# The last part's statistics taken one copy earlier on VectorE, in the opening of a graph-attention kernel's first layer

## The chip, the cores and the metric

The kernel runs on one core of one Trainium2 chip. The metric is the device time of one execution in microseconds; the median of several runs is given. All engines of the core work side by side: TensorE (PE; its weight loads are listed as PEld), VectorE (DVE), ScalarE (ACT), GpSimd (POOL) and SyncE (SP), which issues most of the DMAs. Each engine takes its own instructions in the order in which they are written, and waits on semaphores that other engines raise.

## The reference, cut to what matters

Three graph layers on x (4096 x 256, float32) with a 0/1 adjacency matrix. The change lies in the first layer, in what comes before its large products.

```python
def reference(x, adj, L0_gnn_W, L0_gnn_a, L0_gnn_wtrans, L1_gnn_W_stack):
    h = jnp.maximum(_layernorm(x, axis=-1), 0.0)
    x = x + _L0_gnn_ref(h, adj, L0_gnn_W, L0_gnn_a, L0_gnn_wtrans)
    h = jnp.maximum(_layernorm(x, axis=-1), 0.0)
    x = x + _L1_gnn_ref(h, adj, L1_gnn_W_stack)
    return x

def _L0_gnn_ref(inp, adj, W, a, wtrans):
    h = inp @ W
    Wh1 = h @ a[:F_out, :]
    Wh2 = h @ a[F_out:, :]
    e = jax.nn.leaky_relu(Wh1 + Wh2.T, ALPHA)
    mask = adj > 0
    attention = jax.nn.softmax(jnp.where(mask, e, NEG_INF), axis=1)
    negative_attention = -jax.nn.softmax(jnp.where(mask, -e, NEG_INF), axis=1)
    ...
    return jax.nn.elu(new_h_prime)
```

## The kernel before, in words

The program has three stages one behind the other, each with an opening of its own: `first_block` (the layer above) and twice `attention_layer`. Between the opening of `first_block` and its main part all engines meet at a barrier (L293), so the main part starts when the last engine has finished the opening. Everything later follows from that start; only the first four blocks of the adjacency matrix are fetched ahead of it.

The opening (names that begin with `l0a`) turns 4096 rows of x into the two vectors Wh1 and Wh2 of the layer. The rows are held as 32 tiles of 128 rows, and worked on in 8 groups of 4 tiles, numbered 0 to 7. For the layer norm the groups are joined into 4 parts: part 0 is group 0, part 1 groups 1 and 2, part 2 groups 3 and 4, part 3 groups 5, 6 and 7. The order of the work on each engine is written out by hand.

- **VectorE.** `take_statistics(k)` takes, for part k, one bn_stats per tile (L118) and joins the halves in nine small instructions (L169 to L180). `norm.affine(dve, parts[k], k)` (L143, L145) waits for ScalarE's square root and makes the scale and the shift of each row. `copy_turned(g)` (L365) copies the second half of group g's turned rows out of PSUM. `take_r(g)` (L373, four instructions) takes group g's result into `r_quad`.
- **ScalarE.** For each part k in turn: the square root of the variance (`norm.deviation`, L138), and then for each group of that part the scaling of its 4 tiles (`normalise`, L150), the first half of the copy of the group before (`copy_turned`, L340) and the high part of the group's rows (`high_rows`, L335). The square root of part 3 so stands behind the work on group 4, the last of part 2.
- **TensorE.** For each group: 8 transposes (`turn_group`, L445), and for the group before it 16 matmuls with a single column (L456) and 4 of 512 columns (L462; both in `r_of_group`). The order is transposes of group g, then L456 and L462 of group g-1. L456 needs both halves of the copy of that group, L462 also that `take_r` of the group two before is done. The transposes of group g write to the PSUM buffer of group g-2, and so wait for the copies of g-2.
- **GpSimd** makes the low parts of the rows (L317), behind `high_rows`.

```python
                    for k in range(PARTS):
                        norm.deviation(act, parts[k], k)
                        act.wait_ge(norm.affine_step, 2 * k + 2)
                        for g in range(parts[k].start // TURNS, parts[k].stop // TURNS):
                            normalise(g)
                            if g >= 1:
                                copy_turned(g - 1)
                            high_rows(g)
```

Of the kernel before, what the change touches and what calls it, by code (L numbers as in the profile page):

```python
# [45 lines left out]
def wait(eng, sem, count):  # L46

    if not isinstance(count, int) or count > 0:
        eng.wait_ge(sem, count)
# [159 lines left out]
def first_block(nc, ident_r, x, adj_quads, W, a, wtrans, x1_dram, x1_norm, early, opening):  # L209
# [16 lines left out]
    with ExitStack() as ctx:  # L226
# [17 lines left out]
        with ExitStack() as inner:  # L244
            mem = Memory(nc, inner, "l0a")
            norm_psum = mem.psum("norm_psum", [P, BANK])
            norm = BankedLayerNorm(mem, T, D, norm_psum)
# [22 lines left out]
            parts = [slice(start * TURNS, end * TURNS) for start, end in zip([0] + ends, ends)]  # L270
# [22 lines left out]
            with nc.Block() as block:  # L293
                @block.sync
                def _(sp):
                    tiled = x.rearrange("(t p) d -> p t d", p=P)
                    for k, part in enumerate(parts):
                        sp.dma_start(rows[:, part, :], tiled[:, part, :]).then_inc(rows_in[k], 16)
                    for f in range(ADJ_SLOTS):
                        fetch_adj(sp, f)  # L300
# [53 lines left out]
                @block.vector  # L354
                def _(dve):
                    def take_statistics(k):
                        dve.wait_ge(rows_in[k], 16)
                        for t in range(parts[k].start, parts[k].stop):
                            norm.statistics(dve, rows[:, t, :], t)
                        norm.join(dve, parts[k], k)  # L360

                    def copy_turned(g):
                        dve.wait_ge(h_turns, g + 1)
                        wait(dve, r_ready, g - 1)
                        dve.tensor_copy(h_turned[:, g % 2, 1, :], turn_psum[:, g % 2, 1, :]  # L365
                                        ).then_inc(h_copied[1], 1)

                    def take_r(g):
                        dve.wait_ge(r_ready, g + 1)
                        by_quad = r_psum[:, g % 2, :].rearrange("p (b q c) -> p q b c", q=4, c=QUAD)  # L370
                        for q in range(4):
                            here = slice(q * QUAD, (q + 1) * QUAD)
                            last = dve.tensor_scalar(  # L373
                                r_quad[here, g * P:(g + 1) * P].rearrange("p (b c) -> p b c", c=QUAD),
                                by_quad[here, q, :, :], 1.0 / FAR, None, ALU.mult)
                        last.then_inc(r_copied, 1)

                    take_statistics(0)
                    dve.wait_ge(a_in_sem, 16)
                    dve.wait_ge(ones_made, 1)  # L380
                    norm.affine(dve, parts[0], 0)
                    for k in range(KT):
                        dve.tensor_scalar(a_wide[:, k, :], ones[:], a_in[:, KT + k:KT + k + 1],
                                          1.0, ALU.mult, ALU.mult).then_inc(a_spread, 1)
                    dve.wait_ge(w_turns, 1)
                    dve.tensor_copy(w_turned[:], turn_psum[:, 0, 0, :]).then_inc(w_copied, 1)
                    take_statistics(1)
                    norm.affine(dve, parts[1], 1)
                    dve.wait_ge(u_ready, 1)
                    dve.tensor_copy(u_s[:], u_s_psum).then_inc(u_copied, 1)  # L390
                    dve.tensor_copy(u_r[:], u_r_psum.rearrange("p (k n) -> p k n", n=P)).then_inc(u_copied, 1)
                    copy_turned(0)
                    take_statistics(2)
                    norm.affine(dve, parts[2], 2)
                    copy_turned(1)
                    copy_turned(2)
                    take_r(0)
                    take_statistics(3)
                    norm.affine(dve, parts[3], 3)
                    for g in range(3, GROUPS):  # L400
                        copy_turned(g)
                        take_r(g - 2)
                    take_r(GROUPS - 2)
                    take_r(GROUPS - 1)
                    dve.wait_ge(s_ready, 1)
                    dve.tensor_copy(s_high[:], s_rows).then_inc(s_made, 1)
                    for a in range(4):
                        spot = ident[:, a * QUAD:(a + 1) * QUAD].rearrange("p (o r) -> p o r", o=1)
                        last = dve.tensor_copy(spots[:, a, :, :], spot.to_broadcast([P, 4, QUAD]))
                    last.then_inc(s_made, 1)  # L410
                    for sign in range(2):
                        dve.tensor_reduce(own[:, sign, :], ident.rearrange("p (a r) -> p a r", r=QUAD), AX, ALU.add,
                                          negate=(sign == 1))
                    for q in range(4):
                        dve.tensor_reduce(fold[:, q, :], ident.rearrange("p (a r) -> p r a", r=QUAD), AX, ALU.add)
# [1123 lines left out]
```

## Time and profile before

| what | us |
|---|---|
| median of 3 runs | 2595.66 (2595.59 to 2595.88) |
| the profiled execution | 2592.74 |
| its span, first to last instruction | 2590.9 |
| PE busy in the span | 2492.9 (96%) |
| the opening, up to the barrier | about 56.8 |

The span is what the trace covers; 1.84 us of the profiled execution lie around it. The profiled execution is 2.92 us below the median of the runs. In the rows below, a timeline row gives the start, the duration, the engine, the line, the operation and its tiles, and in square brackets how long the engine had been idle before it and who released it. The ends of matmuls are modelled, so that TensorE's rows overlap a little; their starts are what is to be read.

### The profile page before, as it was taken

The numbers are of one execution on the slowest core, as the hardware profiler recorded it, in microseconds if no ns is written. First come the engines' busy times: TensorE is split into PE (matmuls) and PEld (weight loads), VectorE is DVE, ScalarE is ACT, GpSimd is POOL, SyncE is SP. The second block draws the span as 40 slices with busy tenths as digits, with TensorE's granted clock in tenths as the row PEclk, the third lists the DMA queues.
The fourth block names the chain that finished last, engine by engine and source line by source line (L and its number), as shares of the span: only waits on it lengthen the run. The fifth ranks groups of instructions, "written<-read, shape, count | busy, mean of one in ns | idle before, by whom it ended". The sixth has DMA issues, their size and how long they took to land. (4 is left out here: it accounts for less than half of the span.)

```text
span 2590.9 us, 47911 instructions
## 1 busy us (share of the span) xinstructions
PE 2492.9 (96%) x18492; PEld 2359.4 (91%) x18492; DVE 2189.9 (85%) x2917; ACT 1685.0 (65%) x2316; POOL 1523.2 (59%) x932
## 2 busy tenths in 40 slices
PE   6799999999999979999999999988999999999997
PEld 5688888888888869999999999988999999999997
DVE  6899999999999647888888898895888888888888
ACT  5999999999999655555555555553555555555554
POOL 4899999999999702444444444450344444444446
PEclk9899999999999989999999999999999999999999
DMA  3323323233233121333333333242233333333333
GB/s 119 109 92 92 93 93 92 92 92 93 91 92 92 46 72 52 96 97 107 92 102 103 90 104 102 90 147 78 68 105 111 100 101 111 102 99 111 102 100 105
DMA packets 100979, 248.21 MB, mean 96 GB/s; under 512 B 9360, under 2 KB 51088, under 8 KB 100752
## 3 DMA queue, kind: packets, MB, share of 16 engines
q1 hardware_dynamic: 99424, 244.35, 30.7%
q8 instruction: 147, 2.41, 0.4%
q10 hardware_dynamic: 1328, 0.79, 0.1%
q14 instruction: 80, 0.66, 0.1%
HBM read 232.52 MB, written 12.58 MB: 95 GB/s over the span
## 5 line engine op out<-in xcount | busy, mean ns | idle before, releaser
L91 PE MATMUL l0b_acc<-l_h_parts,l0b_turned_hi 128*128 128x512 f32 x1984 | 726.6, 405 | 19.6 <-POOL l0b_turned_lo L614 19.4
L614 POOL TENSOR_TENSOR l0b_turned_lo<-l0b_turned,l0b_turned_hi 128x1024 fp32r<-128x1024 f32 x256 | 614.5, 2418 | 44.2 <-ACT l0b_turned_hi L651 42.4
L92 PE MATMUL l0b_acc<-l_h_parts,l0b_turned_lo 128*128 128x256 f32 x1984 | 558.3, 281 | 0.0
L91 PEld LDWEIGHTS l0b_acc<-l_h_parts,l0b_turned_hi 128*128 128x128 f32 x1984 | 375.9, 189 | 112.6 <-POOL l0b_turned_lo L614 29.7
L92 PEld LDWEIGHTS l0b_acc<-l_h_parts,l0b_turned_lo 128*128 128x128 f32 x1984 | 374.1, 189 | 0.8
L1219 POOL TENSOR_TENSOR g0b_sum_wide<-g0b_sum_wide,g0b_slab 128x512 f32<-128x512 f32 x150 | 194.5, 1297 | 250.3 <-DVE g0b_masked_psum L1327 244.0
L1219 POOL TENSOR_TENSOR g1b_sum_wide<-g1b_sum_wide,g1b_slab 128x512 f32<-128x512 f32 x150 | 196.2, 1308 | 212.4 <-DVE g1b_masked_psum L1327 205.7
L651 ACT CAST l0b_turned_hi<-l0b_turned 128x1024 fp32r<-128x1024 f32 x256 | 267.9, 1046 | 67.0 <-PE l0b_acc L92 50.0
L80 PE MATMUL g0b_acc<-g_wh_parts,g0b_part_hi 128*128 128x256 f32 x1024 | 293.6, 287 | 6.8 <-DVE g0b_part_lo L1333 5.7
L80 PE MATMUL g1b_acc<-g_wh_parts,g1b_part_hi 128*128 128x256 f32 x1024 | 293.6, 287 | 5.6 <-DVE g1b_part_lo L1333 4.5
L80 PE MATMUL g0b_score_psum<-g0b_q_block,g_vt_hi 128*128 128x256 f32 x1024 | 290.3, 284 | 2.5 <-DVE g0b_q_block L1363 1.4
L80 PE MATMUL g1b_score_psum<-g1b_q_block,g_vt_hi 128*128 128x256 f32 x1024 | 290.2, 283 | 2.0 <-DVE g1b_q_block L1363 1.4
L81 PE MATMUL g1b_score_psum<-g1b_q_block,g_vt_hi 128*128 128x256 f32 x1024 | 289.7, 283 | 0.0
L81 PE MATMUL g0b_score_psum<-g0b_q_block,g_vt_hi 128*128 128x256 f32 x1024 | 289.7, 283 | 0.0
L82 PE MATMUL g1b_score_psum<-g1b_q_block,g_vt_lo 128*128 128x256 f32 x1024 | 289.7, 283 | 0.0
L82 PE MATMUL g0b_score_psum<-g0b_q_block,g_vt_lo 128*128 128x256 f32 x1024 | 289.7, 283 | 0.0
L81 PE MATMUL g0b_acc<-g_wh_parts,g0b_part_hi 128*128 128x256 f32 x1024 | 289.7, 283 | 0.0
L81 PE MATMUL g1b_acc<-g_wh_parts,g1b_part_hi 128*128 128x256 f32 x1024 | 289.6, 283 | 0.0
L82 PE MATMUL g0b_acc<-g_wh_parts,g0b_part_lo 128*128 128x256 f32 x1024 | 289.6, 283 | 0.0
L82 PE MATMUL g1b_acc<-g_wh_parts,g1b_part_lo 128*128 128x256 f32 x1024 | 289.6, 283 | 0.0
L1254 ACT CAST g0b_part_hi<-g0b_masked_psum 128x1024 fp32r<-128x1024 f32 x128 | 130.1, 1016 | 232.1 <-PE g0b_acc L82 125.7
L1254 ACT CAST g1b_part_hi<-g1b_masked_psum 128x1024 fp32r<-128x1024 f32 x128 | 130.1, 1016 | 232.1 <-PE g1b_acc L82 125.5
(249 smaller groups left out, 7450.6 us busy)
## 6 DMA issues: line engine op xcount, KB each, us to landing
g_adj_ring<-in_adj_blocks_dram SPq DMA_DIRECT2D x256, 512.0 KB, 3.6
l_adj_ring<-in_adj_quads_dram SPq DMA_DIRECT2D x128, 512.0 KB, 3.6
l0b_x_in<-in_x_dram SPq DMA_DIRECT2D x32, 128.0 KB, 2.4
x_rows<-l0b_x SPq DMA_DIRECT2D x32, 128.0 KB, 2.4
all_early<-x_rows SPq DMA_DIRECT2D x8, 512.0 KB, 4.3
g0b_y<-x_rows SPq DMA_DIRECT2D x16, 256.0 KB, 4.0
v_rows<-g0b_y SPq DMA_DIRECT2D x16, 256.0 KB, 4.4
all_early<-v_rows SPq DMA_DIRECT2D x8, 512.0 KB, 4.4
```

The source lines that it names most:

```text
L80: pe.matmul(out, lhs_hi, rhs_hi, start=first, stop=False)
L81: pe.matmul(out, lhs_hi, rhs_lo, start=False, stop=False)
L82: return pe.matmul(out, lhs_lo, rhs_hi, start=False, stop=last)
L91: pe.matmul(out, lhs_hi, rhs, start=first, stop=False)
L92: return pe.matmul(out[:, width:], lhs_lo, rhs[:, :width], start=False, stop=False)
L614: pool.tensor_tensor(turned_lo[:, m % PART_RING, :, :], turned[:, m % TURN_RING, :, :], turned_hi[:, m % PART_RING, :, :].bitcast(F32), AL ...
L651: act.copy(turned_hi[:, m % PART_RING, :, :], turned[:, m % TURN_RING, :, :]).then_inc(hi_ready, 1)
L1219: pool.tensor_tensor(sum_wide[:], sum_wide[:], half_of(c, e), ALU.add).then_inc(summed, 1)
L1254: act.copy(part_hi[:, c % 2, :, :], masked_psum[:]).then_inc(hi_made, 1)
```

## The change

Two lines in VectorE's list of the opening move up by two steps: the statistics of part 3 and its scale and shift now stand between the copies of groups 1 and 2, ahead of `take_r(0)` too.

```diff
                     take_statistics(2)
                     norm.affine(dve, parts[2], 2)
                     copy_turned(1)
+                    take_statistics(3)
+                    norm.affine(dve, parts[3], 3)
                     copy_turned(2)
                     take_r(0)
-                    take_statistics(3)
-                    norm.affine(dve, parts[3], 3)
                     for g in range(3, GROUPS):
                         copy_turned(g)
                         take_r(g - 2)
```

VectorE, behind the copy of group 1's turned rows (the rows of the lists are line, operation, output<-inputs, shape, and the semaphores waited for):

```order
 L145 SCALAR_TENSOR_TENSOR l0a_norm_shift<-l0a_norm_psum,l0a_norm_scale 128x8 [waits l0a_norm_affine_step]
 L365 COPY l0a_h_turned<-l0a_turn_psum 128x512 [waits l0a_h_turns]
-L365 COPY l0a_h_turned<-l0a_turn_psum 128x512 [waits l0a_r_ready,l0a_h_turns]
-L373 TENSOR_SCALAR l_r_quad<-l0a_r_psum 32x128 [waits l0a_r_ready]
-L373 TENSOR_SCALAR l_r_quad<-l0a_r_psum 32x128 x3
 L118 BN_STATS l0a_norm_stats<-l0a_rows 128x6 [waits l0a_rows_in3]
 L118 BN_STATS l0a_norm_stats<-l0a_rows 128x6 x11
```

The copy of group 2 and `take_r(0)` no longer stand between the copy of group 1 and part 3's statistics.

VectorE, where the two now stand, behind the scale and the shift of part 3, the first of which waits for ScalarE's square root (`l0a_norm_deviation_ready`):

```order
 L143 RECIPROCAL l0a_norm_scale<-l0a_norm_var 128x12 [waits l0a_norm_deviation_ready]
 L145 SCALAR_TENSOR_TENSOR l0a_norm_shift<-l0a_norm_psum,l0a_norm_scale 128x12 [waits l0a_norm_affine_step]
+L365 COPY l0a_h_turned<-l0a_turn_psum 128x512 [waits l0a_r_ready,l0a_h_turns]
+L373 TENSOR_SCALAR l_r_quad<-l0a_r_psum 32x128 [waits l0a_r_ready]
+L373 TENSOR_SCALAR l_r_quad<-l0a_r_psum 32x128 x3
 L365 COPY l0a_h_turned<-l0a_turn_psum 128x512 [waits l0a_r_ready,l0a_h_turns]
 L373 TENSOR_SCALAR l_r_quad<-l0a_r_psum 32x128 [waits l0a_r_ready]
```

Group 2's copy and `take_r(0)` are now queued behind a wait for ScalarE, with group 3's copy directly behind them.

ScalarE, from the end of group 3's work to the first scaling of group 5, the same in both kernels:

```order
L335 CAST l_h_parts<-l0a_rows 128x4x256 [waits l0a_normed]
L150 ACTIVATE l0a_rows<-l0a_rows,l0a_norm_shift,l0a_norm_scale 128x256 x4
L340 COPY l0a_h_turned<-l0a_turn_psum 128x512 [waits l0a_r_ready,l0a_h_turns]
L335 CAST l_h_parts<-l0a_rows 128x4x256 [waits l0a_normed]
L138 ACTIVATE l0a_norm_var<-l0a_norm_var 128x12 [waits l0a_norm_variance_ready]
L150 ACTIVATE l0a_rows<-l0a_rows,l0a_norm_shift,l0a_norm_scale 128x256 [waits l0a_norm_affine_step]
```

Nothing moved here: part 3's square root (L138, 128x12) stands behind the copy of group 3 (L340), which waits for TensorE's transposes of group 3, and behind the cast of group 4 (L335).

## Rows read from the trace of the kernel before

**Rows 1.** The page: busy time and share of the span of each engine.

```profile
PE 2492.9 (96%) x18492; PEld 2359.4 (91%) x18492; DVE 2189.9 (85%) x2917; ACT 1685.0 (65%) x2316; POOL 1523.2 (59%) x932
```

**Rows 2.** Timeline of PE in the opening: start us, duration us, engine, line, work.

```profile
10.26 1.87 PE L430 MATMUL l0a_u_psum<-l0a_a_in,l0a_w_turned 128*128 128x1 f32 x8 [3.78 <-DVE l0a_w_turned L386]
...
16.95 1.07 PE L445 MATMUL l0a_turn_psum<-all_ident_r,l0a_rows 128*128 128x128 f32 x8 [1.20 <-ACT l0a_rows L150]
17.85 1.84 PE L456 MATMUL l0a_u_psum<-l0a_u_s,l0a_h_turned 128*128 128x1 f32 x16
19.56 3.66 PE L462 MATMUL l0a_r_psum<-l0a_h_turned,l0a_u_r 128*128 128x512 f32 x4
23.05 1.04 PE L445 MATMUL l0a_turn_psum<-all_ident_r,l0a_rows 128*128 128x128 f32 x8
...
27.43 1.04 PE L445 MATMUL l0a_turn_psum<-all_ident_r,l0a_rows 128*128 128x128 f32 x8
28.30 1.84 PE L456 MATMUL l0a_u_psum<-l0a_u_s,l0a_h_turned 128*128 128x1 f32 x16
30.01 1.96 PE L462 MATMUL l0a_r_psum<-l0a_h_turned,l0a_u_r 128*128 128x512 f32 x4
31.81 1.04 PE L445 MATMUL l0a_turn_psum<-all_ident_r,l0a_rows 128*128 128x128 f32 x8
...
36.24 1.04 PE L445 MATMUL l0a_turn_psum<-all_ident_r,l0a_rows 128*128 128x128 f32 x8
...
55.09 1.08 PE L474 MATMUL l0a_u_psum<-l0a_s_high,l0a_spots 128*128 128x32 f32 x8 [2.04 <-DVE l0a_spots L409]
```

**Rows 3.** Timeline of DVE in the opening.

```profile
9.52 0.68 DVE L386 COPY l0a_w_turned<-l0a_turn_psum 128x512 f32<-128x512 f32 x1
...
22.07 0.68 DVE L365 COPY l0a_h_turned<-l0a_turn_psum 128x512 f32<-128x512 f32 x1
24.13 0.69 DVE L365 COPY l0a_h_turned<-l0a_turn_psum 128x512 f32<-128x512 f32 x1 [1.38 <-PE l0a_turn_psum L445]
24.73 1.18 DVE L373 TENSOR_SCALAR l_r_quad<-l0a_r_psum 32x128 f32<-32x128 f32 x4
25.95 4.02 DVE L118 BATCH_NORM_STATS2 l0a_norm_stats<-l0a_rows 128x6 f32<-128x256 f32 x12
...
31.03 0.17 DVE L180 SCALAR_TENSOR_TENSOR l0a_norm_var<-l0a_norm_psum,l0a_norm_var 128x12 f32<-128x12 f32 x1
31.48 0.23 DVE L143 RECIPROCAL l0a_norm_scale<-l0a_norm_var 128x12 f32<-128x12 f32 x1 [0.28 <-ACT l0a_norm_var L138]
...
31.83 0.68 DVE L365 COPY l0a_h_turned<-l0a_turn_psum 128x512 f32<-128x512 f32 x1
```

**Rows 4.** Timeline of ACT in the opening, groups 3 to 5.

```profile
24.64 1.04 ACT L335 CAST l_h_parts<-l0a_rows 128x1024 fp32r<-128x1024 f32 x1
25.59 2.08 ACT L150 ACTIVATE l0a_rows<-l0a_rows,l0a_norm_shift,l0a_norm_scale 128x256 f32<-128x256 f32 x4
28.50 0.58 ACT L340 COPY l0a_h_turned<-l0a_turn_psum 128x512 f32<-128x512 f32 x1 [0.84 <-PE l0a_turn_psum L445]
28.99 1.05 ACT L335 CAST l_h_parts<-l0a_rows 128x1024 fp32r<-128x1024 f32 x1
31.24 0.21 ACT L138 ACTIVATE l0a_norm_var<-l0a_norm_var 128x12 f32<-128x12 f32 x1 [1.20 <-DVE l0a_norm_var L180]
31.95 2.07 ACT L150 ACTIVATE l0a_rows<-l0a_rows,l0a_norm_shift,l0a_norm_scale 128x256 f32<-128x256 f32 x4 [0.50 <-DVE l0a_norm_shift L145]
```

**Rows 5.** Windows: stretch, length, busy us, granted clock PEclk, DMA share, GB/s.

```profile
19.60:23.00 3.40, 3.40 (x5) 1.31 (x6) 1.59 (x9) 2.93 (x7) 2.37 (x2) 0.50 0.80 314
23.00:53.00 30.00, 30.00 (x189) 22.68 (x187) 17.05 (x57) 17.38 (x31) 12.85 (x6) 1.00 0.01 1
...
82.40:87.90 5.50, 5.50 (x18) 4.43 (x19) 4.38 (x8) 5.31 (x8) 4.33 (x3) 0.50 0.34 95
```

## The prediction, made before the changed kernel was run

> **What bounds the kernel now.** I read the page first: TensorE is busy for 96% of the span [rows 1], so time that TensorE loses early is time at the end, unless something later gives it back. Then the timelines of TensorE, VectorE and ScalarE over the opening, and the waits beside them, since an average says nothing of a stage that ends at a barrier after 57 us.
>
> In the opening TensorE waits for ScalarE for 1.20 us before the transposes that start at 16.95 [rows 2], and then not at all: from 23.0 to 53.0 it is busy 30.00 us of 30.00, at a granted clock of 1.00, its upper level of 2.4 GHz [rows 5]. One group's period there is 0.87 us of transposes (27.43 to 28.30), 1.71 us of single-column matmuls (28.30 to 30.01) and 1.80 us of 512-column matmuls (30.01 to 31.81), 4.38 us in all [rows 2]. VectorE and ScalarE wait for it or for each other in that stretch, and that costs nothing. Its next wait is the one of 2.04 us before 55.09, for VectorE's last pieces [rows 2]. So what counts is whether TensorE still gets its copies in time.
>
> In the kernel before it does. VectorE copies group 2 at 24.13, takes the first result at 24.73 and only then, at 25.95, begins part 3's statistics [rows 3]. From there to the end of the variance (31.03 + 0.17 = 31.20) are 5.25 us; ScalarE, which has waited 1.20 us for it, takes the root at 31.24 [rows 4]; the reciprocal follows at 31.48 and the copy of group 3 at 31.83 [rows 3]. TensorE needs that copy only after the transposes that begin at 31.81, and the next transposes but one start at 36.24, 4.43 us later instead of 4.38: the statistics just fit, at a cost of 0.05 us.
>
> **The change, part by part.** Nothing is added or taken away; the same instructions of VectorE run in another order, no DMA is moved, and the other engines' lists are the same.
>
> *The statistics begin earlier.* The copy of group 1 starts at 22.07; a copy hands over about 0.6 us after its start (24.13 to 24.73) [rows 3]. The statistics so begin at 22.68 rather than 25.95, and the variance is ready 5.25 us later, at 27.93. The rows must have landed by then: the DMAs' share is 0.01 from 23.0 on [rows 5], so at worst this costs some 0.3 us, against the 2 us of slack that the next step shows.
>
> *The root does not come much earlier.* It stands on ScalarE behind three things: the scaling of group 4 (25.59 to 27.67), the copy of group 3, which waits for TensorE's transposes of 27.43 and starts at 28.50, and the cast of group 4, which starts at 28.99 [rows 4]. None of these depends on the copy of group 2, so they keep their times. The next instruction starts 0.95 us after a cast does (24.64 to 25.59) [rows 4], so the root starts at 29.94. From the root to the reciprocal are 0.24 us (31.24 to 31.48), from there to the copy 0.35 us (31.48 to 31.83) [rows 3, 4]. The copy of group 2 so starts at 29.94 + 0.59 = 30.53 instead of 24.13, and ends 0.68 us later, at 31.21.
>
> *TensorE waits for that copy.* Its matmuls of group 2 start at 28.30 in the kernel before. After a copy's end it starts in about 0.06 us (9.52 + 0.68 = 10.20, then 10.26) [rows 2, 3], so now at 31.27. That is a new wait of **2.97 us**. `take_r(0)` is queued behind the copy and ends about 31.13 + 1.18 = 32.31, before the 512-column matmuls need it (31.27 + 1.71 = 32.98). The copy of group 3 follows at once, long before its use. I see no second wait: VectorE idles later in the opening, and everything that TensorE asks of it is then one period behind TensorE's new times.
>
> *What the earlier root gives.* Group 5's scaling could start about 1.3 us before its 31.95 [rows 4]. Nobody needs it: in the kernel before it ends at 34.02, and the transposes of group 5 start at 36.24 directly behind TensorE's own work [rows 2]. Worth nothing.
>
> *The clock.* After the wait of 1.20 us, 8 transposes and 16 single-column matmuls, TensorE's clock fell: from 19.6 to 23.0 it was granted 0.50, its lower level of 1.2 GHz [rows 5], and the 512-column matmuls of 19.56 took until 23.05, 3.49 us instead of 1.80 [rows 2]. The new wait makes the like of that stretch, only with a longer idle part: transposes, 2.97 us of nothing, 16 single-column matmuls. I expect one such fall, costing 3.49 - 1.80 = **1.69 us**. From below the term is 0: ahead of 55.09 TensorE had idled 2.04 us, and its matmuls there still kept the quick pace, 0.14 us each [rows 2]. From above the single-column matmuls are hit too: eight of them took 1.87 us at 10.26, as long as sixteen at 17.85 [rows 2], so sixteen would cost another 1.71 us, 3.40 in all. I take the middle value, since the row at 19.56 is the nearest in kind.
>
> The Trainium skill, in "TensorE: Matmul & The Clock Gate", section "Why this matters for your kernels", advises against idle stretches of TensorE between bursts, because the clock falls back after them. Read as a rule on idle time alone, it would count the single-column matmuls as work, and the sum would then more likely be the wait by itself, 2.97 us; by the row at 19.56 it is 4.66. The trace bears out the fall, but shows it after less idleness than here.
>
> *Behind the opening.* The barrier moves with TensorE's end, and so does the main part, whose first adjacency blocks have long landed. There the clock is low again until 87.9: between 82.4 and 87.9 TensorE works 5.50 us at 0.50 [rows 5]. How long that lasts may turn out otherwise once the start is moved. Between the two low stretches seen, 3.4 us and 5.5 us, lie 2.1 us at half the pace, so about 1.05 us either way; I put it at 0 and keep it for the range.
>
> Sum: 2.97 + 1.69 = **4.66 us**. The profiled execution of 2592.74 becomes 2597.4; it lies 2.92 us below the median of the runs, and on that median the forecast is 2595.66 + 4.66 = **2600.3 us**, 0.18% slower.
>
> **The rivals.** First, *the clock holds*: the wait alone, 2595.66 + 2.97 = 2598.6. For it speaks the idle 2.04 us before 55.09, against it the fall at 19.6.
>
> Second, on the far side, *the clock falls while the single-column matmuls run*, so that they and the 512-column ones behind them both go at 1.2 GHz: 2.97 + 3.40 = 6.37 us, 2602.0. It decides if the fall comes before about 31.3, the start of the late matmuls. For it speaks that the wait is more than twice the 1.20 us seen before 16.95, against it that in that one case the fall came only behind them.
>
> Third, *not slower*: the delay is taken up by something with a time of its own, 2595.7. That would need a later step which waits for a DMA issued before the opening ends, and the only ones are the first four adjacency blocks, landed by 23.0 [rows 5]. Fourth, *faster*: ScalarE's 1.20 us of waiting for part 3's variance goes [rows 4], and were TensorE waiting behind ScalarE, the time would be 2594.5. Against it stands TensorE's 30.00 us of 30.00.
>
> **How the numbers follow.** My forecast has a chance of 0.47, the held clock 0.20, the earlier fall 0.20, the absorbed delay 0.08 and the gain 0.05. The range reaches from the held clock with 1.05 us given back behind it (2.97 - 1.05 = 1.92, 2597.5) to the earlier fall with half of that on top (6.37 + 0.5 = 6.9, 2602.6); the two cases left out have 0.13 between them. About 0.2%, or 5.2 us, is what a measurement of this kernel can tell from no change. Beyond it lie the earlier fall and a small part (0.05) of my forecast, where the later clock costs more: slower 0.25. Faster by as much I can work out from no row: 0.02. Within it: 0.73.
>
> **What would show it.** In the changed kernel's trace VectorE's 12 bn_stats should start near 22.7, the reciprocal of 128x12 near 30.2 behind a wait of some 2 us for ScalarE, and the copy of group 2 near 30.5. TensorE should show one new wait, close to 3.0 us, before the matmuls of L456 near 31.3, with VectorE's L365 as the releaser, and a stretch at 0.50 soon after it; `L474` should come near 59.7 instead of 55.09. I am wrong if the matmuls of group 2 start near 28.3 as before, if ScalarE's root starts before its cast of group 4, or if L474 is late while the end of the kernel is not.

## The result, and the profile after

The changed kernel takes 2601.54 us (median of 9 runs, 2600.87 to 2604.01) against 2595.79 us of the kernel before (9 runs, 2594.59 to 2596.69): a ratio of 1.0025, 95% interval 1.0016 to 1.0034. It is slower by 5.75 us at the medians, and by 6.28 us at the means of the same runs, to which the ratio is closer. The forecast was 4.66 us, and the time lies in the stated range. In a second comparison on one chip, told below, the difference was 7.6 us.

The profiled execution took 2600.87 us, 8.13 us more than the one of before. The page shows nothing of it but a little more busy time of TensorE (2492.9 us before [rows 1]), which is the same work, a part of it at a lower clock:

```profile
PE 2497.4 (96%) x18492; PEld 2363.2 (91%) x18492; DVE 2189.6 (84%) x2917; ACT 1685.4 (65%) x2316; POOL 1523.1 (59%) x932
```

The chain of cause is in the opening. VectorE's timeline: start, duration, engine, line, work, and in brackets the idle time before it with its releaser.

```profile
22.78 4.01 DVE L118 BATCH_NORM_STATS2 l0a_norm_stats<-l0a_rows 128x6 f32<-128x256 f32 x12
...
27.86 0.17 DVE L180 SCALAR_TENSOR_TENSOR l0a_norm_var<-l0a_norm_psum,l0a_norm_var 128x12 f32<-128x12 f32 x1
31.94 0.23 DVE L143 RECIPROCAL l0a_norm_scale<-l0a_norm_var 128x12 f32<-128x12 f32 x1 [3.91 <-ACT l0a_norm_var L138]
...
32.29 0.68 DVE L365 COPY l0a_h_turned<-l0a_turn_psum 128x512 f32<-128x512 f32 x1
```

The statistics start at 22.78 instead of 25.95, and the variance is ready at 28.03 instead of 31.20 [rows 3]. But VectorE then idles 3.91 us for ScalarE's root, and the copy of group 2 stands behind it: it starts at 32.29 instead of 24.13. ScalarE's timeline says why the root is late:

```profile
30.26 0.59 ACT L340 COPY l0a_h_turned<-l0a_turn_psum 128x512 f32<-128x512 f32 x1 [0.88 <-PE l0a_turn_psum L445]
30.75 1.05 ACT L335 CAST l_h_parts<-l0a_rows 128x1024 fp32r<-128x1024 f32 x1
31.69 0.21 ACT L138 ACTIVATE l0a_norm_var<-l0a_norm_var 128x12 f32<-128x12 f32 x1
```

The root follows the cast of group 4 without a gap, as it had to by ScalarE's order; the cast follows the copy of group 3, and that follows TensorE's transposes. And TensorE's timeline over the same stretch:

```profile
17.06 1.07 PE L445 MATMUL l0a_turn_psum<-all_ident_r,l0a_rows 128*128 128x128 f32 x8 [1.34 <-ACT l0a_rows L150]
17.96 2.60 PE L456 MATMUL l0a_u_psum<-l0a_u_s,l0a_h_turned 128*128 128x1 f32 x16
20.43 3.76 PE L462 MATMUL l0a_r_psum<-l0a_h_turned,l0a_u_r 128*128 128x512 f32 x4
23.98 1.87 PE L445 MATMUL l0a_turn_psum<-all_ident_r,l0a_rows 128*128 128x128 f32 x8
...
29.19 1.04 PE L445 MATMUL l0a_turn_psum<-all_ident_r,l0a_rows 128*128 128x128 f32 x8
33.12 3.54 PE L456 MATMUL l0a_u_psum<-l0a_u_s,l0a_h_turned 128*128 128x1 f32 x16 [2.89 <-DVE l0a_h_turned L365]
36.52 3.35 PE L462 MATMUL l0a_r_psum<-l0a_h_turned,l0a_u_r 128*128 128x512 f32 x4
39.70 1.04 PE L445 MATMUL l0a_turn_psum<-all_ident_r,l0a_rows 128*128 128x128 f32 x8
...
62.93 1.68 PE L474 MATMUL l0a_u_psum<-l0a_s_high,l0a_spots 128*128 128x32 f32 x8 [2.04 <-DVE l0a_spots L409]
```

The new wait is the 2.89 us before 33.12, on VectorE's L365. Without it the single-column matmuls would have started 0.87 us after the transposes, at 30.06 (as 27.43 to 28.30 in [rows 2]): 3.06 us of delay. The next two pieces then run at nearly half the pace, 3.40 us instead of 1.71 and 3.18 instead of 1.80. The windows, with the granted clock in the column before the DMA share, show it:

```profile
18.90:25.60 6.70, 6.70 (x21) 4.53 (x21) 4.91 (x22) 5.01 (x10) 4.22 (x2) 0.50 0.50 198
25.70:32.60 6.90, 4.53 (x29) 3.28 (x28) 2.82 (x16) 5.34 (x10) 3.10 (x2) 0.99 0.00 0
32.70:39.20 6.50, 6.08 (x19) 4.59 (x20) 3.07 (x10) 1.78 (x4) 1.52 (x1) 0.50 0.01 3
```

There are two low stretches. The second, 32.7 to 39.2, belongs to the new wait. The first is there in the kernel before too, but only from 19.6 to 23.0 [rows 5]; here it lasts from 18.9 to 25.6. It begins before the first moved instruction of VectorE (22.78), and TensorE waits for nobody between 17.06 and its new wait. So the transposes of group 3 come at 29.19 instead of 27.43, 1.76 us late for a reason that is not the change. Two later experiments bear this out from both sides: with the opening of the kernel before up to this point (the one with group 7's wide matmuls first) the same transposes come at 29.04,

```profile
23.69 1.91 PE L445 MATMUL l0a_turn_psum<-all_ident_r,l0a_rows 128*128 128x128 f32 x8
...
29.04 1.04 PE L445 MATMUL l0a_turn_psum<-all_ident_r,l0a_rows 128*128 128x128 f32 x8
```

and with the change in place and the wait filled they come at 27.30 and 27.46. The account up to the next transposes is 1.76 + 3.06 + 1.69 + 1.38 = 7.89 us (39.70 against 31.81). Of this 6.13 us are the change's. The spread of 2 to 3 us over the nine runs of one kernel allows for such differences between single executions, which is why the medians decide.

### The profile page after: what moved, and what is told of

Its sections match the earlier page's. It is cut to its first block and busy times, and to the rows that moved or that the text cites. A ratio compares the mean times of both kernels' runs of the same rounds, so it can differ in the third digit from the quotient of the medians.

```text
span 2599.1 us, 47911 instructions
## 1 busy us (share of the span) xinstructions
PE 2497.4 (96%) x18492; PEld 2363.2 (91%) x18492; DVE 2189.6 (84%) x2917; ACT 1685.4 (65%) x2316; POOL 1523.1 (59%) x932
```

## The experiments

Each kernel was run beside the kernel before on the same chip; "above" and "below" are against its median there.

**The changed kernel again.** No edit.

> The changed kernel once more, beside the three below. My theory (the copy of group 2 stands behind a wait for ScalarE's root, and the clock falls once because of the wait): TensorE's new wait before L456 is again 2.9 to 3.1 us, with one stretch at 0.50 behind it, and the time is 4.7 us above the kernel before if only the 512-column matmuls fall into it, 6.4 us if the single-column ones do as well. Rival (the difference is one of the clock alone, whatever the order): the wait is there, but where the low stretches lie elsewhere the time is within 2 us of the kernel before.

2602.43 us against 2594.83, 1.0029 (1.0017 to 1.0040), 7.6 us above. TensorE's timeline and its clock:

```profile
28.97 1.04 PE L445 MATMUL l0a_turn_psum<-all_ident_r,l0a_rows 128*128 128x128 f32 x8
32.90 3.55 PE L456 MATMUL l0a_u_psum<-l0a_u_s,l0a_h_turned 128*128 128x1 f32 x16 [2.89 <-DVE l0a_h_turned L365]
36.31 3.76 PE L462 MATMUL l0a_r_psum<-l0a_h_turned,l0a_u_r 128*128 128x512 f32 x4
39.86 1.92 PE L445 MATMUL l0a_turn_psum<-all_ident_r,l0a_rows 128*128 128x128 f32 x8
41.57 2.24 PE L456 MATMUL l0a_u_psum<-l0a_u_s,l0a_h_turned 128*128 128x1 f32 x16
43.67 1.96 PE L462 MATMUL l0a_r_psum<-l0a_h_turned,l0a_u_r 128*128 128x512 f32 x4
```

```profile
32.20:41.90 9.70, 9.00 (x31) 6.86 (x31) 3.44 (x11) 2.15 (x5) 1.81 (x1) 0.50 0.00 0
```

The wait is the same to 0.01 us: 32.90 against 29.84. The low stretch behind it is longer, 32.2 to 41.9, and takes in the transposes and a part of the next single-column matmuls: 1.70 + 1.75 + 0.84 + 0.39 = 4.68 us. My theory holds for the wait; its figure of 6.4 us is passed. The rival falls: 1.54 us of lateness are there before the wait (28.97 against 27.43), and 7.7 us are added behind it, on TensorE's path and in the median alike.

**The statistics alone.** Against the changed kernel, the scale and the shift go back behind the first result:

```diff
                     take_statistics(3)
-                    norm.affine(dve, parts[3], 3)
                     copy_turned(2)
                     take_r(0)
+                    norm.affine(dve, parts[3], 3)
```

> Only the statistics of part 3 move up; the scale and the shift stay behind the first result. My theory: VectorE is free again when the variance is done, at about 27.9, the copy of group 2 ends at about 28.6 and TensorE waits 0.3 us instead of 3.0; no new fall of the clock; 0.3 us above the kernel before, at most 2 us where the clock falls all the same. Rival (the 5.25 us of statistics by themselves make the copy late): the wait before L456 stays at 2 us or more and the time 4 us or more above the kernel before.

2594.61 us against 2594.83, 0.9999 (0.9990 to 1.0008). Two rows of VectorE and two of TensorE:

```profile
27.98 0.68 DVE L365 COPY l0a_h_turned<-l0a_turn_psum 128x512 f32<-128x512 f32 x1
28.58 1.18 DVE L373 TENSOR_SCALAR l_r_quad<-l0a_r_psum 32x128 f32<-32x128 f32 x4
```

```profile
29.22 1.04 PE L445 MATMUL l0a_turn_psum<-all_ident_r,l0a_rows 128*128 128x128 f32 x8
30.09 1.84 PE L456 MATMUL l0a_u_psum<-l0a_u_s,l0a_h_turned 128*128 128x1 f32 x16
```

The copy of group 2 now starts right behind the variance and ends at 28.66, and TensorE goes from its transposes into L456 without a wait. (Of the 0.3 us expected nothing is seen, since TensorE was late itself, by the first low stretch.) So the 5.25 us of statistics cost nothing at their new place that these runs can tell. In an execution with the short first low stretch the 0.3 us of waiting would be there, and whether the clock falls behind them no trace shows. The loss of the changed kernel comes with the two instructions of `norm.affine`, that is with the wait they bring along.

**The root ahead.** The changed kernel, with ScalarE's root of part 3 directly behind the scaling of group 4:

```diff
                     for k in range(PARTS):
-                        norm.deviation(act, parts[k], k)
+                        if k < 3:
+                            norm.deviation(act, parts[k], k)
...
                             normalise(g)
+                            if g == 4:
+                                norm.deviation(act, parts[3], 3)
                             if g >= 1:
                                 copy_turned(g - 1)
```

> The changed kernel, with ScalarE's root of part 3 directly behind the scaling of group 4, ahead of the copy of group 3 and the cast. My theory: the root is taken at about 28.0 instead of 29.9, the copy of group 2 ends at 29.2 and TensorE waits 1.0 us; 1.0 us above the kernel before if the clock holds, 2.7 us if it falls for the 512-column matmuls. Rival (the wait is for something else than the root's place): the wait stays near 3.0 us and the time 4.7 us or more above.

2597.24 us against 2594.83, 1.0012 (1.0003 to 1.0021), 2.4 us above. ScalarE and TensorE (lines behind the edit stand three further down):

```profile
29.21 0.20 ACT L138 ACTIVATE l0a_norm_var<-l0a_norm_var 128x12 f32<-128x12 f32 x1
```

```profile
29.11 1.04 PE L448 MATMUL l0a_turn_psum<-all_ident_r,l0a_rows 128*128 128x128 f32 x8
30.62 2.07 PE L459 MATMUL l0a_u_psum<-l0a_u_s,l0a_h_turned 128*128 128x1 f32 x16 [0.48 <-DVE l0a_h_turned L368]
32.56 3.49 PE L465 MATMUL l0a_r_psum<-l0a_h_turned,l0a_u_r 128*128 128x512 f32 x4
35.89 1.04 PE L448 MATMUL l0a_turn_psum<-all_ident_r,l0a_rows 128*128 128x128 f32 x8
```

The root is taken at 29.21 and not at 28.0, because ScalarE is late too in this execution (the transposes of group 3 come at 29.11 instead of 27.43). The wait shrinks to 0.48 us of idle time, 0.64 us of delay (30.62 against 29.98): the place of the root is what made it. And yet 1.76 us more are lost, for even behind this short wait the clock falls, and the single-column matmuls take 1.94 us and the wide ones 3.33. That is the case that I had priced at 2.7 us.

**The wait filled.** The changed kernel, with spare 512-column matmuls into a PSUM buffer that is free at that moment, while TensorE waits; first three, then four of them:

```diff
-                        for k in range(KT):
-                            pe.wait_ge(h_copied[k], g + 1)
+                        pe.wait_ge(h_copied[0], g + 1)
+                        if g == 2:
+                            spare = rows[:, 0:2, :].rearrange("p t d -> p (t d)")
+                            for _ in range(3):
+                                pe.matmul(turn_psum[:, 0, 0, :], ident, spare, start=True, stop=True)
+                        pe.wait_ge(h_copied[1], g + 1)
```

> The changed kernel, with three spare 512-column matmuls (2.7 us) into a free PSUM buffer while TensorE waits for the copy of group 2. My theory: the copy comes when it came, L456 of group 2 starts 3.0 us late, but the clock keeps its upper level there: 3.0 us above the kernel before. Rival (the loss is all wait, and the low stretch costs nothing at the end): the same time as the changed kernel. Second rival (the fall has to do with the single-column matmuls and not with the wait): the low stretch stays, and so does the time.

With three: 2599.76 us against 2594.83, 1.0017 (1.0009 to 1.0026), 4.9 us above, and not the 3.0 that I expected.

```profile
28.17 2.74 PE L455 MATMUL l0a_turn_psum<-l0a_rows,all_ident_r 128*128 128x512 f32 x6
31.13 1.95 PE L460 MATMUL l0a_u_psum<-l0a_u_s,l0a_h_turned 128*128 128x1 f32 x16 [0.22 <-DVE l0a_h_turned L365]
32.94 3.41 PE L466 MATMUL l0a_r_psum<-l0a_h_turned,l0a_u_r 128*128 128x512 f32 x4
36.14 1.33 PE L445 MATMUL l0a_turn_psum<-all_ident_r,l0a_rows 128*128 128x128 f32 x8
...
59.65 1.08 PE L478 MATMUL l0a_u_psum<-l0a_s_high,l0a_spots 128*128 128x32 f32 x8 [2.04 <-DVE l0a_spots L409]
```

```profile
33.40:36.60 3.20, 3.20 (x7) 1.36 (x6) 0.57 (x2) 0.00 (x0) 0.00 (x0) 0.50 0.00 0
```

(Lines behind the edit stand four further down: L460 is L456, L478 is L474. The rows count each float32 matmul that is not a transpose twice: the three spare ones are x6, and the 16 single-column and 4 wide ones of a group are 8 and 2 in the code.) The single-column matmuls nearly keep their pace now (1.81 us), but 0.22 us of idle time were left, and behind the single-column matmuls the clock falls all the same; the wide ones take 3.20 us. From the end of the transposes at 28.17 to L474 are 31.48 us, 4.69 more than in the kernel before (28.30 to 55.09). The second rival is right on the low stretch and wrong on the time, which is 2.7 us below that of the changed kernel beside it (2602.43).

> Four spare 512-column matmuls (3.6 us) in place of three, so that TensorE goes from them into L456 of group 2 without an idle moment. With three it still idled 0.22 us and the clock fell behind L456. My theory now (the fall comes where an idle piece and single-column matmuls meet): L456 of group 2 starts 3.6 to 3.7 us late, the clock holds there, and the time is 3.6 us above the kernel before, less than with three although more work is done. Rival (the single-column matmuls alone bring the fall): the low stretch of some 3.4 us behind L456 stays and the time is 5 us or more above.

With four: 2597.33 us against 2594.38, 1.0010 (1.0002 to 1.0019), 2.95 us above.

```profile
28.33 3.60 PE L455 MATMUL l0a_turn_psum<-l0a_rows,all_ident_r 128*128 128x512 f32 x8
31.77 1.84 PE L460 MATMUL l0a_u_psum<-l0a_u_s,l0a_h_turned 128*128 128x1 f32 x16
33.47 1.96 PE L466 MATMUL l0a_r_psum<-l0a_h_turned,l0a_u_r 128*128 128x512 f32 x4
35.27 1.04 PE L445 MATMUL l0a_turn_psum<-all_ident_r,l0a_rows 128*128 128x128 f32 x8
...
58.50 1.08 PE L478 MATMUL l0a_u_psum<-l0a_s_high,l0a_spots 128*128 128x32 f32 x8 [2.04 <-DVE l0a_spots L409]
```

```profile
23.10:58.00 34.90, 33.35 (x197) 24.15 (x195) 18.07 (x64) 17.43 (x31) 12.79 (x6) 1.00 0.00 1
```

In this execution there is no idle moment before L456 and no fall: from 23.1 to 58.0 the clock stays at 1.00, the pieces behind the wait take 1.70 and 1.80 us, and from 28.33 to L474 are 30.17 us, 3.38 more than in the kernel before, which is the delay of L456 (31.77 - 28.33 = 3.44) and nothing else. One spare matmul more, and TensorE arrives 1.3 us earlier. In these two traces the clock's share of the change's cost is one of its own, and with four it is gone.

How far that carries is less certain. The two intervals overlap, so the times don't prove the gain. The execution shown with four, 2595.42 us, is the fastest of its 11, and low stretches differ from one execution to another; but the median, 2.95 us above, also fits the wait without a fall. And the fourth spare matmul does two things at once: it closes the idle moment, and it puts 0.9 us more of wide matmuls right ahead of the single-column ones. No run separates the two.

**Wide matmuls first.** Three versions of the kernel before, meant to test the fall near 19 us and to gain time: in group 0, in group 7 or in both, L462 runs ahead of L456.

```diff
+                        if g in (0, 7) and g < GROUPS - 1:
+                            wide()
+                            single_columns().then_inc(r_ready, 1)
+                        elif g in (0, 7):
+                            wide().then_inc(r_ready, 1)
+                            single_columns()
+                        else:
+                            single_columns()
+                            wide().then_inc(r_ready, 1)
```

> The kernel before, with the 512-column matmuls of group 0 ahead of its single-column ones. My theory (the fall in every kernel's opening near 19 us comes from the wait of 1.2 us together with the single-column matmuls behind it): no fall there, the 512-column matmuls take 1.8 us instead of 3.5; TensorE then waits some 0.5 us for the copy of group 1, and 1.1 us or a little more are gained over the kernel before. Rival (the fall follows the wait whatever comes next): the low stretch stays, and the time is that of the kernel before within 0.5 us.

Group 0: 2593.54 us against 2594.38, 0.9996 (0.9988 to 1.0005).

```profile
16.75 1.94 PE L445 MATMUL l0a_turn_psum<-all_ident_r,l0a_rows 128*128 128x128 f32 x8 [1.19 <-ACT l0a_rows L150]
18.48 3.02 PE L467 MATMUL l0a_r_psum<-l0a_h_turned,l0a_u_r 128*128 128x512 f32 x4
...
23.04 1.07 PE L445 MATMUL l0a_turn_psum<-all_ident_r,l0a_rows 128*128 128x128 f32 x8
```

(L467 is L462 here, and L458 is L456.) Inconclusive. In this execution no fall is seen, but the transposes at 16.75 already go at half the pace of those of [rows 2] (1.73 us to the next piece instead of 0.90), and the wide matmuls take 2.86 us; the next transposes come at 23.04, as before at 23.05.

> The kernel before, with the 512-column matmuls of group 7 ahead of its single-column ones, so that VectorE takes the last result while TensorE still runs the single-column ones. Expected: L474 starts 1.2 us earlier against the transposes of group 7, and the time is 1.2 us below the kernel before. Rival (VectorE's later pieces are the bound of the end of the opening): L474 moves but the barrier doesn't, and the time stays.

Group 7: 2594.10 us against 2594.38, 0.9999 (0.9990 to 1.0008).

```profile
52.65 1.84 PE L458 MATMUL l0a_u_psum<-l0a_u_s,l0a_h_turned 128*128 128x1 f32 x16
55.31 1.08 PE L489 MATMUL l0a_u_psum<-l0a_s_high,l0a_spots 128*128 128x32 f32 x8 [0.82 <-DVE l0a_spots L409]
```

TensorE idles 0.82 us ahead of L474 (L489 here) instead of 2.04, the 1.2 us expected. The rival falls in the traces: TensorE's first matmul behind the opening follows 13.10 us after L474 in both kernels (68.19 behind 55.09, and 68.41 behind 55.31), so what follows moves with it. The scatter of the runs hides the gain.

> Both of the two above: 2.3 us below the kernel before if each gives what is expected of it, and the sum of the two measured ones in any case, since they touch different ends of the opening.

Both: 2592.25 us against 2594.38, 0.9993 (0.9985 to 1.0002); 2.1 us below at the medians, where the two measured ones add up to 1.1.

> The kernel before with the 512-column matmuls first in groups 0 and 7, once more, since its interval just touched no change. If the 2.1 us of the first time were real: 1 to 3 us below the kernel before, of which 1.2 us at the end of the opening (TensorE idles 0.8 us before L474 instead of 2.0). If they were scatter: within 1 us.

Both once more: 2592.81 us against 2595.51, 0.9994 (0.9985 to 1.0003). Twice below, by 2.1 and 2.7 us at the medians and 1.8 and 1.6 by the ratios, and each interval just touches no change: a gain of this size is likely and not proven.

> The same with one spare 256-column matmul into a free PSUM buffer, between the transposes of group 0 and those of group 1, where TensorE waits 1.2 us for ScalarE. If the idle piece is what brings TensorE's clock down, or keeps it down, in the opening: the transposes of group 1 and the matmuls of group 0 behind them take 0.9, 1.8 and 1.7 us, TensorE waits for the copy of group 1, and the time is 1 us or more below the one without the spare. If not: the same time as without.

With a spare matmul in the wait of 1.2 us: 2593.62 us against 2595.51, 0.9994 (0.9985 to 1.0003), no better than without.

```profile
16.90 1.20 PE L445 MATMUL l0a_turn_psum<-all_ident_r,l0a_rows 128*128 128x128 f32 x8 [0.26 <-ACT l0a_rows L150]
17.94 1.88 PE L467 MATMUL l0a_r_psum<-l0a_h_turned,l0a_u_r 128*128 128x512 f32 x4
...
22.94 2.59 PE L458 MATMUL l0a_u_psum<-l0a_u_s,l0a_h_turned 128*128 128x1 f32 x16 [0.51 <-DVE l0a_h_turned L365]
25.39 3.76 PE L467 MATMUL l0a_r_psum<-l0a_h_turned,l0a_u_r 128*128 128x512 f32 x4
```

The spare does its work: the wide matmuls take 1.72 us and the first fall is gone. But TensorE is now early and waits 0.51 us for the copy of group 1, and behind that wait, again one ahead of single-column matmuls, the clock falls, which the pieces of 22.94 and 25.39 show.

## Why the prediction was right, and where it was not

*The wait: right.* 2.97 us was forecast as the delay of L456, 3.06 us was measured in both executions of the changed kernel, with the releaser named and for the reason named: the copy queued behind a wait for a root that ScalarE's own order keeps late. The two experiments that undo it confirm both links. With the scale and the shift left behind, the loss is gone (0.9999); with the root ahead, the wait falls to 0.64 us of delay. The steps to the wait hold as well: root, reciprocal and copy came at 31.69, 31.94 and 32.29, which less the 1.76 us of the first low stretch is 29.93, 30.18 and 30.53, as worked out. For the same reason VectorE waited 3.91 us for the root and not some 2.

*The earlier root gives nothing: right.* ScalarE has the scaling of group 5 done long before TensorE asks for it. The only gain is the 0.05 us that the statistics had cost in their old place: from the transposes of group 4 to L474 are 23.23 us (39.70 to 62.93) instead of 23.28 (31.81 to 55.09).

*The clock: right in kind, too small.* The step that failed is "I take the middle value, since the row at 19.56 is the nearest in kind". I put the fall behind the single-column matmuls, 1.69 us. In both executions it came before their start, as the second rival has it, and cost 3.07 and 4.68 us; the second is above the 3.40 that I held for the upper bound, since the low stretch went on into the next group. With the wait the change costs 6.1 and 7.7 us in the profiles, 5.75 and 7.6 us at the medians. A wait more than twice as long as the one that I took for the pattern was the argument for that rival, and I should have followed it. The range held because it took that rival in; the 7.6 us of the second comparison are more than the 6.9 at its upper end. "Slower", by more than 5.2 us, had been given 0.25, and "within it" 0.73; both differences of the medians lie beyond. The row for the lower bound is not steady either: behind the same 2.04 us of idling L474 took 1.08 us in the kernel before and 1.68 in the changed one, where the clock fell during it (0.50 from 64 to 65).

The advice of the Trainium skill that the prediction weighed ("TensorE: Matmul & The Clock Gate", section "Why this matters for your kernels": no idle stretches between bursts) is borne out in kind by the one trace with four spare matmuls, where nothing is idle and the clock holds. The reading as a rule on idle time alone, with 2.97 us as the sum, is not: the clock fell behind the wait of 2.89 us, and behind idle pieces of 0.48 and 0.22 us.

*The base: off, without harm.* I saw that the profiled execution of before lay 2.92 us below its median and carried the difference over. A part of it has a name now: its first low stretch was a short one, 19.6 to 23.0, where both executions of the changed kernel show 6.3 us or more.

*The later low stretch, put at 0 with 1.05 us either way: not contradicted.* In the profiled execution L474 is 7.84 us late and the whole 8.13 us longer; in the second one L474 is 9.23 us late (64.32) and the span 9.3 us longer (2600.2). What the stretches behind the opening add is 0.3 and 0.1 us.

*A slip.* The lower end of the range, 2595.66 + 1.92, is 2597.6 and not 2597.5; nothing hangs on it.

## What to carry to other kernels

When work is moved up in an in-order queue, move the part that waits for nobody, and leave the part that waits where its event has come: here twelve statistics moved at no cost that the runs show (0.9999), and the two small instructions behind them held a copy that TensorE needed. Price a new wait on TensorE together with the clock, since the fall that comes with it can cost as much as the wait or more (here 3.07 and 4.68 us beside 3.06). Where such a wait has to stay, spare matmuls up to its last moment may get much of that back: here the loss was 2.95 us with them and 7.6 without, in two comparisons.

## What the hardware showed that I had not expected

In this opening TensorE's clock fell behind idle pieces as short as 0.48 us and 0.22 us when 16 single-column matmuls came next, and held through the same matmuls when nothing was idle (1.00 from 23.1 to 58.0, 33.35 us of it busy; the rest is the wait before L474). More work took less time in these two traces: with four spare matmuls TensorE reached L474 1.3 us earlier, counted from its transposes, than with three.

The place and length of the low stretches differ from one execution to another of the same kernel: 6.5 us and 9.7 us behind the same wait. And the clock column should not be read alone at the start of a trace: in the kernel with group 0's wide matmuls first it gives 1.00 for every microsecond from 16 to 40, while eight transposes took 1.73 us where they take 0.90 at the upper level.
